# Reordered loads, conditioning products and waits in a fused attention and feed-forward kernel

### Which function is being tuned?

```python
# L0: blocks of tokens vote on one vector per batch, which is added to every token
block_repr = inputs.reshape(B, 8, 64, H).sum(axis=2)
keys = einsum('bnh,kh->bnk', block_repr, Wk); keys = keys / rms(keys) * rms_weight
attn = softmax(einsum('bnh,h->bn', keys, cond[1]))
attended = einsum('bn,bnh->bh', attn, block_repr)
x = x + (layernorm(x + attended @ Wo.T) * ln_gamma + ln_beta)
# L1: a transformer block with adaptive norms; the result is added to x once more
shift1, scale1, gate1, shift2, scale2, gate2 = split(cond @ ada_w + ada_b, 6)
q, k, v = heads((layernorm(x) * (1 + scale1) + shift1) @ qkv_w + qkv_b)
y = x + gate1 * (softmax(q @ k.T * DH**-0.5) @ v @ out_w + out_b)
z = y + gate2 * (gelu((layernorm(y) * (1 + scale2) + shift2) @ ffn_w1 + ffn_b1) @ ffn_w2 + ffn_b2)
return x + z
```

### What does the change do?

- `cond` and then part 0 of the conditioning weights are loaded first on queue SP, ahead of Wk and x; parts 2 and 5 are loaded together, behind the transposes of Wo. `cond` is transposed by itself, first, and part 0's product stands ahead of the transposes of Wk; the biases are transposed behind these.
- Part 1's product stands around the first projection product, part 2's and most of part 5's ahead of the transposes of x (part 5 stood behind K and Q of head 0). The banks, copies (`keep_ada`) and waits follow. GpSimd makes Q's last three low parts behind the second norm's moments.
- The last head's reciprocal and transposes on VectorE hang on Y tiles, those of heads 7 and 11 on the second Y tile and not on the last V tile; the scaling of batch 1 hangs on Q of head 1 and not on S of head 0.
- Batch 0's x is read back ahead of the transposed input at head 55, and not behind it.

```diff
@@ -144,10 +144,10 @@
     put(ACT_EXTRA, ("Q", LAG - 1) if _n == 0 else ("O", _n - 1), *[("cut", _n, j) for j in range(TT)])
     if _n < NH - 1:
         put(ACT_EXTRA, ("Q", LAG - 1) if _n == 0 else ("O", _n - 1), ("back", _n + 1))
-    _next = clump_tiles(_n)[1][:2] if clump(_n) else (("K", _n + 1), ("Q", _n + 1))
+    _next = clump_tiles(_n)[0][:2] if _n == NH - 1 else clump_tiles(_n)[1][:2] if clump(_n) else (("K", _n + 1), ("Q", _n + 1))
     put(DVE_EXTRA, ("S", _n, 2), ("inv", _n, 0))
     put(DVE_EXTRA, ("S", _n, 3), ("inv", _n, 1), ("inv", _n, 2))
-    _late = ("V", 0, 0, 1) if _n == 1 else clump_tiles(_n)[1][3] if _n in (7, 11) else _next[1]
+    _late = ("V", 0, 0, 1) if _n == 1 else clump_tiles(_n)[0][1] if _n in (7, 11) else _next[1]
     put(DVE_EXTRA, _next[0], ("inv", _n, 3))
     put(DVE_EXTRA, _late if _n in (1, 7, 11) else _next[0], ("turn", _n, 0))
     put(DVE_EXTRA, _late, ("turn", _n, 1), ("turn", _n, 2), ("turn", _n, 3))
@@ -162,7 +162,7 @@
         put(DVE_EXTRA if _i in hats_on_dve else ACT_EXTRA, hats[_i], ("hat0", b, _i))
 
 
-put_norm(1, [("Q", 0)] * 4, ("S", 0, 3), [("S", 1, 3)] * 2 + [("Q", 2)] * 2, [("S", 2, 3)] * 4, (0, 1, 2))
+put_norm(1, [("Q", 0)] * 4, ("Q", 1), [("S", 1, 3)] * 2 + [("Q", 2)] * 2, [("S", 2, 3)] * 4, (0, 1, 2))
 for _b in (2, 3):
     _n = HG * _b
     _v = clump_tiles(_n - 1)[1]
@@ -271,7 +271,7 @@
         pro = ps_m[:, 2, :]
         ada_rows = sums[0:B, :, :]
         adaT = [pro[:, 288:320], ps_s[:, 2, 0:32]]
-        ada_bank = [ps_s[:, 3, :], ps_m[:, 0, :], ps_s[:, 0, :], ps_m[:, 1, :], ps_m[:, 0, :], ps_s[:, 1, :]]
+        ada_bank = [ps_s[:, 3, :], ps_s[:, 2, :], ps_s[:, 0, :], ps_m[:, 1, :], ps_s[:, 1, :], ps_s[:, 3, :]]
         four = [ps_s[:, j, :] for j in range(4)]
 
         def f(ap):
@@ -483,11 +486,12 @@
             def load_ada(c):
                 sp.dma_start(ada_buf[c][:, :, :], ada_v[c]).then_inc(adaw_loaded[c], 16)
 
+            sp.dma_start(cond_sb, cond).then_inc(cond_loaded, 16)
+            load_ada(0)
             sp.dma_start(Wk_sb[:, :, :], Wk.rearrange("(r p) h -> p r h", p=P)).then_inc(wk_loaded, 16)
             for b in range(B):
                 sp.dma_start(acc[:, tiles(b), :], rows(x, b)).then_inc(x_loaded[b], 16)
             sp.dma_start(Wo_sb[:, :, :], Wo.rearrange("(r p) h -> p r h", p=P)).then_inc(wo_loaded, 16)
-            load_ada(0)
             sp.dma_start(wide[:, 0, :], bcast(gamma, P)).then_inc(gamma_loaded, 16)
             load_first(MK, qkv_v[MK][0])
             load_ada(1)
@@ -495,13 +499,13 @@
             sp.dma_start(wide[:, 1, :], bcast(beta, P)).then_inc(beta_loaded, 16)
             for c in (3, 4):
                 load_ada(c)
-            sp.wait_ge(wT_psum, KT)
-            load_ada(2)
+            sp.wait_ge(wT_psum, 2 * KT)
+            for c in (2, 5):
+                load_ada(c)
             sp.wait_ge(proj_sb, 1)
             sp.dma_start(proj_mid, proj_rows).then_inc(proj_stored, 16)
             sp.wait_ge(proj_stored, 16)
             load_proj(1)
-            load_ada(5)
             sp.wait_ge(raw_free, 1)
             load_first(MV, qkv_v[MV][0])
 
@@ -548,6 +552,9 @@
                     sp.wait_ge(m_free, AT[("Y", 0, B - 1, TT - 1)] + 1)
                     load_bias(ffn_b2)
                 nxt = n + 1
+                if n == NH - 9:
+                    sp.wait_ge(raw_free, 4 * G)
+                    load_x_back(0)
                 if h == 3 and SLOTS <= nxt < NH:
                     ng, nb, _ = head(nxt)
                     if nxt == SLOTS:
@@ -575,9 +582,6 @@
                 if n == NH - 4:
                     sp.wait_ge(res_done, TT)
                     load_gate(2, 2)
-                if n == NH - 9:
-                    sp.wait_ge(raw_free, 4 * G)
-                    load_x_back(0)
                 if n == NH - 2:
                     store_xx(1)
                 if n == NH - 1:
@@ -792,9 +796,9 @@
             half_inverse_std(0)
             first_beta(range(2, 4))
             half_inverse_std(1)
-            first_lows(MQ, range(1, 4))
             half_inverse_std(2)
             half_inverse_std(3)
+            first_lows(MQ, range(1, 4))
             add_proj(1)
             split_pieces(MV, MV, 2, src=raw2)
             add_beta(1)
@@ -907,7 +911,6 @@
 
         @block.scalar
         def _(act):
-            act.dma_start(cond_sb, cond).then_inc(small_loaded, 16)
             act.dma_start(bias_rows[0:48, :], qkv_b.rearrange("(r c) -> r c", c=P)).then_inc(small_loaded, 16)
             act.dma_start(bias_rows[48:64, :], ffn_b1.rearrange("(r c) -> r c", c=P)).then_inc(small_loaded, 16)
             act.dma_start(bias_rows[64:88, :], ada_b.rearrange("(r c) -> r c", c=P)).then_inc(small_loaded, 16)
@@ -919,6 +922,11 @@
             def turned_weight(m, k):
                 act.wait_ge(wT_psum, KT * m + k + 1)
                 nc.scalar.copy((WkT, WoT)[m][:, k, :], ps_m[:, k % 2, :]).then_inc(wT_sb, 1)
+
+            def keep_ada(n):
+
+                act.wait_ge(ada_psum, n + 1)
+                nc.scalar.copy(ada_rows[:, n, :], ada_bank[(0, 1, 3, 4)[n]][0:B, :]).then_inc(ada_rows_sb, 1)
 
             for k in range(KT):
                 turned_weight(0, k)
@@ -929,15 +937,11 @@
                 turned_weight(1, k)
             act.wait_ge(score_exp_in, 1)
             nc.scalar.activation(soft[:, 32:64], soft[:, 32:64], ACT.Exp).then_inc(score_exp, 1)
-
-            def keep_ada(n):
-
-                act.wait_ge(ada_psum, n + 1)
-                nc.scalar.copy(ada_rows[:, n, :], ada_bank[(0, 1, 3, 4)[n]][0:B, :]).then_inc(ada_rows_sb, 1)
-
             keep_ada(0)
             for mat in (MK, MQ):
                 act.wait_ge(first_loaded[mat], 16)
+                if mat == MQ:
+                    keep_ada(1)
                 for q in range(4):
                     at = piece(mat, q)
                     src = at(first_raw[mat])
@@ -947,7 +951,6 @@
                     nc.scalar.copy(at(W[:, mat, HI]), src).then_inc(first_hi, 1)
             act.wait_ge(proj_psum, 1)
             nc.scalar.copy(proj_rows, ps_m[0:B, 1, :]).then_inc(proj_sb, 1)
-            keep_ada(1)
             keep_ada(2)
 
             def first_hat(i):
@@ -955,10 +958,9 @@
                 nc.scalar.activation(x4[:, i, :], acc[:, i, :], ACT.Identity, bias=shift[:, i:i + 1],
                                      scale=rstd[:, i:i + 1]).then_inc(hat_act, 1)
 
-            for i in range(2):
+            for i in range(3):
                 first_hat(i)
             keep_ada(3)
-            first_hat(2)
 
             def hi(dst, bank, bias):
                 if bias is None:
@@ -1064,6 +1066,8 @@
                 dve.wait_ge(dve_step, count[0])
 
             v = nc.vector
+            dve.wait_ge(cond_turned, 1)
+            v.tensor_copy(condT[:, :, :], pro[:, 96:112].rearrange("p (k b) -> p k b", b=B)).then_inc(pro_condT, 1)
             for b in range(B):
                 dve.wait_ge(x_loaded[b], 16)
                 t = TT * b
@@ -1076,8 +1080,7 @@
             link(v.tensor_copy(cols[:, :], small_cols[:, 0:64]))
             link(v.tensor_scalar(cols[:, 0:H], cols[:, 0:H], SCALE, None, ALU.mult))
             link(v.tensor_copy(ada_bcol[:, :, :], small_cols[:, 64:88].rearrange("p (c k) -> p c k", k=KT)))
-            link(v.tensor_scalar(ada_bcol[:, 1:5:3, :], ada_bcol[:, 1:5:3, :], 1.0, None, ALU.add))
-            v.tensor_copy(condT[:, :, :], small_cols[:, 96:112].rearrange("p (k b) -> p k b", b=B)).then_inc(pro_condT, 1)
+            v.tensor_scalar(ada_bcol[:, 1:5:3, :], ada_bcol[:, 1:5:3, :], 1.0, None, ALU.add).then_inc(cols_sb, 1)
             dve.wait_ge(pro_blocksT, 1)
             v.tensor_copy(blocksT[:, :, :], pro[:, 128:256].rearrange("p (k n) -> p k n", n=32)) \
                 .then_inc(pro_blocksT_sb, 1)
@@ -1190,7 +1193,7 @@
             dve.wait_ge(var_half, 1)
             for i in range(2):
                 centre(i)
-            dve.wait_ge(ada_rows_sb, 1)
+            dve.wait_ge(ada_rows_sb, 2)
             for i in range(2, TT):
                 first_sum(i)
             dve.wait_ge(rstd_half, 1)
@@ -1295,12 +1298,15 @@
         def _(pe):
             mm, tr = nc.tensor.matmul, nc.tensor.transpose
             pe.wait_ge(consts, 1)
-            pe.wait_ge(small_loaded, 64)
             small_cols = ps_m[:, 3, :]
-            tr(small_cols[:, 0:88], bias_rows[:, :], ident[0:88, 0:88])
+            pe.wait_ge(cond_loaded, 16)
             for k in range(KT):
-                last = tr(small_cols[:, 96 + B * k:96 + B * k + B], cond_sb[:, P * k:P * k + P], ident[0:B, 0:B])
-            last.then_inc(pro_cols, 1)
+                last = tr(pro[:, 96 + B * k:96 + B * k + B], cond_sb[:, P * k:P * k + P], ident[0:B, 0:B])
+            last.then_inc(cond_turned, 1)
+
+            def turn_biases():
+                pe.wait_ge(small_loaded, 48)
+                tr(small_cols[:, 0:88], bias_rows[:, :], ident[0:88, 0:88]).then_inc(pro_cols, 1)
 
```

(44 more changed lines are left out.)

### Where does the old version spend its time?

The page is one execution under the profiler, slowest core; times in us unless marked ns, Lnnn a source line. Parts: engine busy times, 40 slices in busy tenths (PEclk is TensorE's granted clock), DMA queues, the critical chain, the costliest instruction groups (busy, mean ns, idle before and its releaser), DMA issues.

```text
span 1488.3 us, 18000 instructions
## 1 busy us (share of the span) xinstructions
PE 1462.6 (98%) x6431; PEld 1188.0 (80%) x6431; DVE 822.1 (55%) x1470; ACT 631.8 (42%) x1270; POOL 864.7 (58%) x897
## 2 busy tenths in 40 slices
PE   7999999999999999999999999999999999999998
PEld 4478788888888888888888888878878888888886
DVE  3678575646455473645547374578653276542225
ACT  2356565625345263534526354443635122422221
POOL 1989885868455286846528684663766465542300
PEclk9999999999999999999999999999999999999999
DMA  9566646567464556746455674737571424151002
GB/s 358 200 161 201 196 149 199 181 233 240 144 198 133 178 161 208 221 146 199 126 186 167 201 227 150 227 104 249 162 212 59 126 72 156 56 185 57 0 0 57
DMA packets 211373, 241.28 MB, mean 162 GB/s; under 512 B 11556, under 2 KB 142716, under 8 KB 208724
## 3 DMA queue, kind: packets, MB, share of 16 engines
q1 hardware_dynamic: 174168, 172.81, 37.4%
q10 hardware_dynamic: 37116, 67.33, 14.1%
HBM read 151.98 MB, written 88.10 MB: 161 GB/s over the span
## 4 chain that ended last, share of the span: by engine, by line
PE 85%; POOL 6%; DVE 3%; ACT 2%; DMA 2%; issue 2%; SPq 1%; ACTq 0%; DVEq 0%; POOLq 0%
PE ps_m L1391 61%; PE ps_s L1391 22%; POOL probT L811 2%; DMA acc<-in_x 1%; POOL prob L805 1%; DMA raw<-x_mid 1%; DVE stats L1133 1%; POOL W L709 1%; POOL W L686 1%; PE ps_m L1399 0%; PE ps_s L1336 0%; DVE prob L1270 0%; ACT prob L1019 0%; ACT ps_m L985 0%; PE ps_m L1329 0%
## 5 line engine op out<-in xcount | busy, mean ns | idle before, releaser
L811 POOL TENSOR_TENSOR probT<-probT 128x512 fp32r<-128x512 f32 x256 | 324.9, 1302 | 305.4 <-ACT probT L1039 304.8
L1391 PE MATMUL ps_m<-xT,W 128*128 128x512 f32 x1536 | 359.0, 389 | 0.2 <-DVE xT L1216 0.2
L1391 PEld LDWEIGHTS ps_m<-xT,W 128*128 128x128 f32 x1536 | 288.2, 188 | 61.2 <-DVE xT L1216 1.5
L967 ACT ACTIVATE QK<-ps_m,cols 128x512 fp32r<-128x512 f32 x128 | 87.8, 692 | 268.6 <-PE ps_m L1391 268.5
L1019 ACT ACTIVATE prob<-ps_s,neg_max 128x512 f32<-128x512 f32 x256 | 172.8, 689 | 46.3 <-DVE neg_max L1260 36.0
L1391 PE MATMUL ps_s<-QK 128*128 128x512 f32 x768 | 186.2, 391 | 2.9 <-DVE QK L1218 2.9
L805 POOL TENSOR_SCALAR prob<-prob,row_inv 128x512 f32<-128x512 f32 x256 | 174.8, 704 | 23.3 <-DVE row_inv L1265 22.5
L1391 PE MATMUL ps_m<-probT,V 128*128 128x512 f32 x768 | 185.7, 390 | 1.7 <-POOL probT L811 1.7
L1270 DVE STREAM_TRANSPOSE prob<-prob 128x512 f32<-128x512 f32 x256 | 166.1, 687 | 25.6 <-POOL prob L805 24.5
L1391 PE MATMUL ps_m<-W,O 128*128 128x512 f32 x768 | 177.9, 390 | 1.7 <-DVE acc L1256 1.7
L1218 DVE SCALAR_TENSOR_TENSOR QK<-ps_m,cols,QK 128x512 fp32r<-128x512 f32 x128 | 95.4, 747 | 152.2 <-ACT QK L967 152.1
(11 more groups left out here) (151 smaller groups left out, 1374.4 us busy)
## 6 DMA issues: line engine op xcount, KB each, us to landing
p_mid<-prob SPq DMA_DIRECT2D x256, 256.0 KB, 5.7
probT<-p_mid ACTq DMA_DIRECT2D x256, 256.0 KB, 4.1
xT<-xT_mid SPq DMA_DIRECT2D x48, 512.0 KB, 7.1
raw<-in_L_cond_qkv_w SPq DMA_DIRECT2D x12, 1024.0 KB, 7.7
xT_mid<-xT SPq DMA_DIRECT2D x4, 2048.0 KB, 9.4
raw_w<-in_L_cond_ffn_w SPq DMA_DIRECT2D x8, 1024.0 KB, 8.4
raw<-in_L_cond_ffn_w SPq DMA_DIRECT2D x7, 1024.0 KB, 10.3
acc<-in_x SPq DMA_DIRECT2D x4, 1024.0 KB, 11.9
```

What stands on the lines that cost most here:

```text
L811: nc.gpsimd.tensor_tensor(low, f(low), f(probT[:, HI, j, :]), ALU.subtract).then_inc(c_lo, 1)
L967: nc.scalar.activation(dst, bank, ACT.Identity, bias=bias).then_inc(hi_done, 1)
L1391: last = mm(out_ap, stationary(a, k), moving(c, k), start=(k == 0 and n == 0), stop=(k == last_k - 1 and n == len(PAIRS) - 1))
```

### What were the times without the change?

| | |
|---|---|
| time, median of 3 | 1490.26 us (1490.03 to 1491.19) |
| the profiled execution's own time | 1489.99 us |
| its span | 1488.3 us |
| TensorE (PE) busy | 1462.6 us, 98% |
| VectorE (DVE) busy | 822.1 us, 55% |
| ScalarE (ACT) busy | 631.8 us, 42% |
| GpSimd (POOL) busy | 864.7 us, 58% |
| DMA | 241.28 MB, mean 162 GB/s |
| TensorE's share of the chain that ended last | 85% |

### What did the forecast say?

TensorE, busy for 98% of the span once the heads run, was taken as the bound. 1490.3 - 6.0 (waits removed) + 0.4 (waits returning) + 2.5 (opening) = 1487.2; stated 1487.0 us, between 1485.3 and 1489.2.

### What happened to the run time?

The kernel needs nearly the same time, 0.30% less.

The changed kernel takes 1485.98 us (median of 8 runs, 1484.48 to 1487.86), the kernel before 1490.42 us beside it (median of 8, 1489.96 to 1491.20). The ratio is 0.9970, with a 95% interval of 0.9959 to 0.9981: 4.4 us or 0.3% faster. The profiled execution took 1487.02 us (before: 1489.99 us) and spans 1485.3 us (before: 1488.3 us). So the trace is of a run 1 us above the median, and shows 3.0 of the 4.4 us.

The account below looks back on a forecast made before the run.

Parts of the forecast that it names:

- The slow case: Whole kernel: the transposes' full 4.3 us delay reaches the scores and half the later waits only move elsewhere, about 1491.6 us.
- The late waits: TensorE's waits for VectorE's output additions (1.7 us), GpSimd's low parts (1.7 us) and, at 979 us, Q and K (1.6 us) go.
- The residual is held up by x coming back late: Wait at 979 us: x read back ahead of the transposed input no longer holds VectorE up, 1.6 us off.
- The last head's reciprocal lets GpSimd split earlier: Near the end: reciprocal and transposes behind output tiles let GpSimd split the feed-forward weight earlier; its low-part waits total 1.7 us.
- Some 0.4 us come back behind the late waits: Behind the removed waits of TensorE: some 0.4 us of other waits come back.
- The opening: x 3.0 us later: Opening: one more 1 MB load and a small one stand ahead of x, which lands some 3.0 us later.
- The projection product ends 2.2 us later: Opening: three quarters of another conditioning part replace one of 3.54 us; the first projection product ends about 2.2 us later.
- The transposes end 4.3 us later, the first scores start 2.5 us later: Opening: waiting for Q's weights and running all conditioning parts first delays transposes some 4.3 us, first scores about 2.5 us.
- ScalarE's scaling of batch 1, behind Q of head 1, takes 1.0 us off: Before the second head's scores: scaling moved behind Q of head 1 removes 1.0 us of waits for Q and K.

Follow-up runs that it names:

- the changed kernel's second profile: The changed kernel run once more, unedited, on the same chip as the old opening with late edits and moved scaling: 1486.88 us, ratio 0.9970 to the kernel before.

### Why was the prediction right, and which terms were wrong?

The prediction was 1487.0 us, within 1485.3 to 1489.2 us, with 0.51 for a gain above 0.2%; the kernel took 1485.98 us, 0.30% less than before. The direction and its reason hold: the gain comes from waits of TensorE taken away between heads 7 and 63, and a slower opening gives some of it back. The late edits alone (VectorE's reciprocals and transposes of heads 7, 11 and 63 behind output tiles, and x read back earlier), on the old opening, took the kernel 6.5 us down, to 1484.89 us; the new opening (the order of the loads, of the conditioning's products and of GpSimd's low parts) with the moved scaling, but with the late edits undone, made it slower, 1493.75 us beside 1491.35 us. **The main cause of the measured 4.4 us is thus that VectorE and GpSimd no longer stand in front of TensorE at four places (6.9 us in the trace, of which 1.3 us come back at head 18), less what the conditioning's new place costs (2.7 us by the second head's scores, with the moved scaling already counted).** Without the new opening, but with the scaling moved, the kernel took 1482.22 us, and the changed one 1486.88 us on the same chip. The slow case that the prediction named, with the whole delay of the transposes reaching the scores and half of the later waits only moving elsewhere, did not come; its 1491.6 us lay outside the prediction's own range.

- *The late waits are worth 1.7 + 1.7 + 1.6 us, less some 0.4 us that come back.* Right places, wrong size: TensorE gained 1.08, 0.99, 2.19 and 2.64 us there, 6.9 us and not 5.0. A listed idle time starts only where the row ahead of it ends, and in a full stream the next row starts before that: at the first place, behind head 7, 0.79 us pass from the start of one row to the next without the wait, and 1.95 us passed with it, 1.16 us more for 0.92 us of listed idle time. In the feed-forward, 12 matmuls that take 2.72 us from start to start took 5.31 us with 1.65 us of listed waits among them.
- *The residual is held up by x coming back late.* Right. Before, VectorE waited 4.81 us for that load, until 966.6 us, finished the four tiles at 978.3 us and made K's and Q's low parts only then; TensorE stood for 1.63 us at 979 us. Issued ahead of the transposed input it is in time, and the low part of K ends at 976.2 us, without the wait. The first of VectorE's additions and TensorE's scores before, and those scores in the changed kernel:

```profile
966.64 0.69 DVE L1156 TENSOR_TENSOR acc<-acc,wide 128x512 f32<-128x512 f32 x1 [4.81 <-DMA raw<-x_mid]
979.05 3.23 PE L1391 MATMUL ps_s<-QK 128*128 128x512 f32 x12 [1.63 <-DVE QK L1218]
```

```profile
979.12 2.88 PE L1403 MATMUL ps_s<-QK 128*128 128x512 f32 x12
```

- *The last head's reciprocal lets GpSimd split earlier.* Right. It came at 1096.9 us, GpSimd stood idle for it for 9.46 us, and then made the low parts of head 61 one by one too late: TensorE waited 0.22, 0.71 and 0.72 us for them. Now it comes at 1085.1 us, the split starts at 1092.9 us (GpSimd now waits 4.85 us for the load of the weight), and the low parts at 1107.7 and not 1110.4 us.
- *Some 0.4 us come back behind the late waits.* Too small. A wait for Q and K at head 18, listed with 0.41 and 0.57 us, cost 1.27 us in the trace. There ScalarE issues four loads ahead of the exponentials. It takes 3.9 to 4.0 us in both traces (1.8 us at the next head), but begins at 338.85 and not 336.87 us, 2.0 us later, while TensorE is only 0.65 us behind. The waits stand in all seven later profiles, those of either part alone too, and not in the one profile of the kernel before; whether that kernel has them in other runs, and what sets them, is open.
- *The opening: x 3.0 us later.* Right: 20.70 and not 17.72 us.
- *The projection product ends 2.2 us later.* Wrong: it started and ended 3.7 us later (it started at 37.44 and 33.72 us). Two things were left out. The product of the keys took 6.02 us and not 5.15 us: both are above the 3.60 us of the full clock, and in this run the clock rose later in it (in the changed kernel's second profile it took 5.09 us, and the projection product started 3.0 us later). And one part of the conditioning had been hiding work: with three quarters of another in its place TensorE was done at 36.7 us, and waited 0.72 us for VectorE's attended column. This took 1.50 us and not 0.49 us:

```profile
35.88 1.50 DVE L1109 TENSOR_SCALAR prob<-soft 128x512 f32<-128x512 f32 x1
37.30 1.23 DVE L1111 TENSOR_TENSOR soft<-soft 128x16 f32<-128x16 f32 x1
```

```profile
35.83 5.12 POOL L713 TENSOR_TENSOR W<-raw,W 128x512 fp32r<-128x512 f32 x4 [3.21 <-ACT W L951]
```

  GpSimd began its first low part of K's weights (some 1.3 us each) 0.05 us ahead of it; before, x was earlier, the column was done at 32.6 us, and GpSimd began at 35.0 us. The 16-element operation behind it took 1.23 us and not 0.17 us. All five profiles with the new opening have 1.50 and 1.23 or 1.24 us, and all three with the old one 0.49 and 0.17 us. The Trainium skill, "SBUF — State Buffer", section "SBUF: two separate sides", states an exclusive lock that is held for a whole instruction, with the other side blocked, between GpSimd and those VectorE operations that run in a two-port mode or, against a GpSimd operation that reads SBUF, have two SBUF inputs. The durations here agree: each took some 1.0 us more, beside GpSimd instructions of 1.3 us. Which mode the first of the two ran in no trace shows.
- *The transposes end 4.3 us later, the first scores start 2.5 us later.* Nearly right in size, 4.6 and 2.8 us, and in part by luck: the kernel before, in its one profile, ran the 16 transposes at about half the clock (3.55 us, and 1.94 us in the profile with the late edits alone), the changed one at the full clock. TensorE did wait 2.5 us for ScalarE to finish Q's weights at 48 us, and ran the parts ahead of the transposes. But the gate (VectorE's addition to a conditioning vector) between Q and the scores cost 1.25 us: with that addition moved ahead of K and Q, where VectorE is idle, the wait was 0.40 and not 1.65 us. And in the profiled run the scores behind it ran at half the clock, 4.52 us and not 3.04 us, which no term had. The Trainium skill, "TensorE: Matmul & The Clock Gate", section "What's actually happening", states that TensorE falls to half its clock when it has been idle, and rises again with activity; the trace agrees in kind (0.50 behind stretches with waits), though the same wait of 1.65 us left the full clock in two other profiles, and that of 2.49 us at 48 us left it in all five.
- *ScalarE's scaling of batch 1, behind Q of head 1, takes 1.0 us off.* Too small: the changed kernel makes up 1.6 us between the first and the second head's scores, and so does the kernel with the late edits when the scaling is moved in it. Put back into the changed kernel, it cost 2.3 us there in one pair of profiles, with waits of 1.10 and 0.58 us.

The terms that were too small on either side nearly cancelled in the profiled run (-3.0 us, forecast -3.3 us): that the sum came so near is luck, the direction is not. The median gained 4.4 us. The changed kernel's 17 times fall in two groups, 1484.5 to 1485.7 us and 1486.3 to 1488.4 us. The profiled runs, one of each, are 1487.02 us with the half clock at the first scores and 1484.92 us without it (2.96 us for the 12 matmuls). The mean granted clock goes with the groups, 0.996 in all eight of the lower and 0.994 or 0.995 in all nine of the upper. So this fall probably makes the groups; that was not tested.

### What carries over to other kernels?

When one engine is the bound at 98%, list its waits by place and take them one by one: at each, find what stands in front of the releaser in its own order of work, and move that behind. Price a wait from starts to starts of the stream around it, not by the idle time alone. Take the parts of a change apart when one of them only moves work: here the part that filled an idle TensorE early delayed the loads that the chain needs, put new waits behind them, and cost 4.7 us of what the rest had won. And do not take one profile as the base of an opening in which the clock changes: here equal rows of TensorE differed by 1.5 to 1.6 us between profiles, with the old opening and with the new.

### What did the runs show of the hardware?

The column of the granted clock reads 1.00 from the start of the span although TensorE begins slowly: part 0 of the conditioning, first in the new opening, took 5.3 to 6.6 us for eight matmuls that take 3.60 us later, and with the old opening eight block sums took 1.88 us (0.99 us at the full clock) under a 1.00. The early part of that column is no reading; durations of equal instructions are.

Waits of 0.54 to 1.43 us between small matmuls were followed by 0.50 from 20 to 28 us in five profiles of five; the wait of 1.65 us ahead of the first scores was followed by half the clock in two profiles, and by the full one in two. With the old opening a wait of 2.2 to 2.3 us ahead of the transposes of x was followed by slow ones in two profiles (16 in 3.55 and 3.48 us) and by fast ones in one (1.94 us). With the new opening a wait of 2.49 us at 48 us was followed by the full clock in five of five. So the length of one wait alone does not tell which follows.

A VectorE operation of 0.17 us (16 elements for each partition) took 1.23 us beside a GpSimd operation of about 1.3 us, in five profiles of five.
